# One product and one sum per pair of batches on VectorE, in a graph network's edge loop

### Which function is being tuned?

```python
h = jax.nn.relu(edge_feat @ W1 + b1)
w = (h @ W2 + b2).reshape(e, 4, MUL, MUL)
w_000, w_011, w_101, w_110 = (w[:, 0], w[:, 1], w[:, 2], w[:, 3])
s_e = s[src]
v_e = v[src]
sh0 = edge_sh[:, 0]
sh1 = edge_sh[:, 1:4]
m0 = ALPHA * (jnp.einsum('ei,eio->eo', s_e * sh0[:, None], w_000)
              + C110 * jnp.einsum('eim,em,eio->eo', v_e, sh1, w_110))
m1 = ALPHA * (jnp.einsum('ei,em,eio->eom', s_e, sh1, w_011)
              + jnp.einsum('eim,eio->eom', v_e * sh0[:, None, None], w_101))
out0 = jax.ops.segment_sum(m0, dst, num_segments=n)
out1 = jax.ops.segment_sum(m1.reshape(e, MUL * 3), dst, num_segments=n).reshape(n, MUL, 3)
# then + self interaction, + x, and a layer norm of each node's 32 values
```

### What does the change do?

Before, `messages` multiplies the vectors of its batch by `sh1` into `v_sh1` (4 tiles, 96 elements on each partition) and sums over `m` into the last 8 columns of `inputs`, for every batch. Now an even batch does both for itself and the next one (8 tiles, 192 elements), after waiting for the rows of both, and an odd batch does neither. `inputs` becomes one tensor with both turns and `v_sh1` doubles. The last two batches of the kernel (`tail` is 6) do it each for itself, as before. The number of multiplications and additions is the same.

```diff
--- before.py
+++ after.py
@@ -94,7 +94,7 @@
     nodes_pad = x_cols.shape[1]
     quarter = nodes_pad // QUARTERS
     n_steps = quarter // NODE_STEP
-    assert n_iters >= 4 and n_steps >= 4 and tail >= 2 and 1 <= tail_tiles <= TILES
+    assert n_iters >= 4 and n_steps >= 4 and tail >= 2 and tail % 2 == 0 and 1 <= tail_tiles <= TILES
     assert nodes_pad == QUARTERS * n_steps * NODE_STEP >= n_nodes + WINDOW
     assert X_VEC + S_COL == HALF
     highs = high_consts.shape[1]
@@ -157,8 +157,8 @@
         picked_terms = sb("picked_terms", [P, ROW, highs])
 
         hidden = [sb(f"hidden{s}", [P, 2, P]) for s in range(2)]
-        inputs = [sb(f"inputs{s}", [P, TILES, ROW + MUL]) for s in range(2)]
-        v_sh1 = sb("v_sh1", [P, TILES, 3, MUL])
+        inputs = sb("inputs", [P, 2, TILES, ROW + MUL])
+        v_sh1 = sb("v_sh1", [P, 2 * TILES, 3, MUL])
         prod_s = sb("prod_s", [P, TILES, MUL, MUL])
         sum_s = sb("sum_s", [P, TILES, MUL])
         prod = [sb(f"prod{s}", [P, TILES, BLOCKS, TERMS, MUL]) for s in range(2)]
@@ -557,7 +557,7 @@
                     act.wait_ge(sh_in[u // LOAD], 16 * i + 16)
                 at_least(act, prods_done, UNROLL * i + u - 1)
                 for t in range(n):
-                    op = act.activation(inputs[u % 2][:, t, 0:ROW], rows[:, u, t, :], ACT.Copy,
+                    op = act.activation(inputs[:, u % 2, t, 0:ROW], rows[:, u, t, :], ACT.Copy,
                                         scale=sh_slot[u // LOAD][:, u % LOAD, t, 0:1])
                 op.then_inc(scaled, 1)
 
@@ -704,20 +704,29 @@
                 out=fold_w, in0=fold_sum[:, :].broadcast_to([P, ROW]), scalar=-1.0 / ROW, in1=fold_w,
                 op0=ALU.mult, op1=ALU.add).then_inc(fold_weights, 1)
 
-            def messages(i, u, n, between):
+            def messages(i, u, n, first_of, between):
+
                 g = UNROLL * i + u
                 shv = sh_slot[u // LOAD][:, u % LOAD, 0:n, :]
-                r, y, w, p = (a[:, 0:n] for a in (rows[:, u], inputs[u % 2], w_ps[u % 2], prod[u % 2]))
+                r, y, w, p = (a[:, 0:n] for a in (rows[:, u], inputs[:, u % 2], w_ps[u % 2], prod[u % 2]))
 
                 at_least(dve, msg_ready, g)
-                dve.wait_ge(gathered[u], landed(i, u, n))
-                if is_picked(i, u):
-                    dve.wait_ge(selected, pick_for(i, u))
-                if u % LOAD == 0:
-                    dve.wait_ge(sh_in[u // LOAD], 16 * i + 16)
-                dve.tensor_tensor(v_sh1[:, 0:n, :, :], r[:, :, 0:S_COL].rearrange("p t (m i) -> p t m i", m=3),
-                                  shv[:, :, 1:4].unsqueeze(3).broadcast_to([P, n, 3, MUL]),
-                                  ALU.mult).then_inc(v_sh1_done, 1)
+                if first_of > 0:
+                    for v in range(u, u + first_of):
+                        dve.wait_ge(gathered[v], landed(i, v, n))
+                        if is_picked(i, v):
+                            dve.wait_ge(selected, pick_for(i, v))
+                    if u % LOAD == 0:
+                        dve.wait_ge(sh_in[u // LOAD], 16 * i + 16)
+                    if first_of == 2:
+                        k, r2 = 2 * TILES, rows[:, u:u + 2].rearrange("p b t c -> p (b t) c")
+                        sh2 = sh_slot[u // LOAD][:, u % LOAD:u % LOAD + 2].rearrange("p b t c -> p (b t) c")
+                        to = inputs[:, :, :, B_COL:B_COL + MUL].rearrange("p b t c -> p (b t) c")
+                    else:
+                        k, r2, sh2, to = n, r, shv, y[:, :, B_COL:B_COL + MUL]
+                    dve.tensor_tensor(v_sh1[:, 0:k, :, :], r2[:, :, 0:S_COL].rearrange("p t (m i) -> p t m i", m=3),
+                                      sh2[:, :, 1:4].unsqueeze(3).broadcast_to([P, k, 3, MUL]),
+                                      ALU.mult).then_inc(v_sh1_done, first_of)
 
                 dve.wait_ge(w_ready, g + 1)
                 dve.tensor_tensor(prod_s[:, 0:n, :, :],
@@ -725,9 +734,10 @@
                                   r[:, :, S_COL:ROW].unsqueeze(2).broadcast_to([P, n, MUL, MUL]),
                                   ALU.mult).then_inc(prod_s_done, 1)
 
-                dve.wait_ge(v_sh1_done, g + 1)
-                dve.tensor_reduce(y[:, :, B_COL:B_COL + MUL], v_sh1[:, 0:n, :, :].rearrange("p t m i -> p t i m"),
-                                  AX_X, ALU.add).then_inc(b_done, 1)
+                if first_of > 0:
+                    dve.wait_ge(v_sh1_done, g + first_of)
+                    dve.tensor_reduce(to, v_sh1[:, 0:k, :, :].rearrange("p t m i -> p t i m"),
+                                      AX_X, ALU.add).then_inc(b_done, first_of)
 
                 dve.wait_ge(scaled, g + 1)
                 at_least(dve, scattered, g - 1)
@@ -898,7 +908,9 @@
                             return node
 
                         picks_before(i, u, first, last)
-                        node = messages(i, u, tiles(u, last), between)
+                        paired = not last or u < tail - 2
+                        first_of = 1 if not paired else 2 if u % 2 == 0 else 0
+                        node = messages(i, u, tiles(u, last), first_of, between)
                         if slow:
                             sum_edges(i, u, tiles(u, last))
                         if before and slow:
```

### Where does the old version spend its time?

The page is one execution under the profiler, slowest core; times in us unless marked ns, Lnnn a source line. Parts: engine busy times, 40 slices in busy tenths (PEclk is TensorE's granted clock), DMA queues, the critical chain, the costliest instruction groups (busy, mean ns, idle before and its releaser), DMA issues.

```text
span 3664.9 us, 99635 instructions
## 1 busy us (share of the span) xinstructions
PE 3337.5 (91%) x25837; PEld 1690.2 (46%) x25837; DVE 3300.7 (90%) x8557; ACT 2173.6 (59%) x8626; POOL 2698.4 (74%) x2838
## 2 busy tenths in 40 slices
PE   5999999999999999999999999999999999999997
PEld 2444444444444444444444444444444444444443
DVE  7989998989999999999999999999999999999997
ACT  4656555656565656556556565655656565656565
POOL 7777777777777777777777777777777777777772
PEclk9999999999999999999999999999999999999999
DMA  4111111111111111111111111111111111111111
GB/s 114 32 32 32 32 32 32 32 33 32 32 32 32 32 33 32 32 32 32 32 32 30 32 32 32 32 32 32 32 32 32 32 32 32 32 32 32 32 32 35
DMA packets 222632, 125.39 MB, mean 34 GB/s; under 512 B 147743, under 2 KB 196852, under 8 KB 222196
## 3 DMA queue, kind: packets, MB, share of 16 engines
q0 software_dynamic: 90688, 46.61, 9.5%
q1 hardware_dynamic: 131924, 78.55, 8.3%
HBM read 123.32 MB, written 1.60 MB: 34 GB/s over the span
## 4 chain that ended last, share of the span: by engine, by line
PE 56%; DVE 21%; issue 15%; DVEq 7%; DMA 0%; SPq 0%; ACT 0%; ACTq 0%
PE pick_ps L447 28%; PE hid_ps L408 8%; DVE win_sum L848 7%; PE w_ps L423 7%; PE win_ps L434 6%; DVEq L854 5%; PE win_ps L464 4%; DVE v_sh L718 3%; DVE prod L734 3%; PE w_ps L417 3%; DVE prod L744 2%; DVE rows L796 2%; DVE sum_s L751 1%; DVE prod_s L723 1%; DVE picked_terms L787 1%
## 5 line engine op out<-in xcount | busy, mean ns | idle before, releaser
L390 POOL DMA_INDIRECT rows<-x_rows_dram,src_slot x2834 | 2698.2, 952 | 910.6 <-issue 847.4
L560 ACT ACTIVATE inputs<-rows,sh_slot 128x32 f32<-128x32 f32 x3125 | 744.0, 310 | 479.9 <-DVE rows L796 475.6
L548 ACT ACTIVATE hidden<-hid_ps,b_sb 128x256 f32<-128x256 f32 x782 | 364.0, 465 | 986.8 <-PE hid_ps L408 983.3
L423 PE MATMUL w_ps<-w_sb,hidden 64*128 64x256 f32 x6250 | 804.6, 377 | 0.2
L447 PE MATMUL pick_ps<-x_high,masks 128*128 128x384 bf16 (+1 forms) x2328 | 774.8, 333 | 1.2
L447 PE MATMUL pick_ps<-x_mid,masks 128*128 128x384 bf16 (+1 forms) x2328 | 766.9, 329 | 0.0
L447 PE MATMUL pick_ps<-x_low,masks 128*128 128x384 bf16 (+1 forms) x2328 | 766.9, 329 | 0.0
L734 DVE TENSOR_TENSOR prod<-w_ps,inputs 128x768 f32<-128x768 f32 x782 | 740.0, 946 | 0.0
L567 ACT ACTIVATE dist<-cst,dst_sb 128x32 f32<-128x32 f32 x3125 | 739.2, 310 | 0.0
L434 PE MATMUL win_ps<-prod,onehot 128*32 128x360 f32 x6250 | 637.3, 479 | 10.3 <-DVE prod L754 6.6
L423 PEld LDWEIGHTS w_ps<-w_sb,hidden 64*128 64x128 f32 x6250 | 603.0, 189 | 61.5 <-ACT hidden L548 1.0
(11 more groups left out here) (68 smaller groups left out, 2446.6 us busy)
## 6 DMA issues: line engine op xcount, KB each, us to landing
feat_slot<-feat_dram SPq DMA_DIRECT2D x196, 256.0 KB
rows<-x_rows_dram,src_slot POOLq DMA_INDIRECT x2834, 2.4
node_slot<-pick_keys_dram SPq DMA_DIRECT2D x292, 32.0 KB
sh_slot<-sh_dram SPq DMA_DIRECT2D x196, 32.0 KB
src_slot<-src_dram SPq DMA_DIRECT2D x196, 8.0 KB
y_sb<-x_table_dram SPq DMA_DIRECT2D x1, 1664.0 KB, 11.1
dst_sb<-dst_dram SPq DMA_DIRECT2D x1, 1568.0 KB, 6.7
first_sb<-dst_first_dram SPq DMA_DIRECT2D x1, 1568.0 KB, 10.5
```

The lines of the kernel that those rows point to most:

```text
L390: pool.indirect_dma_start(out=rows[:, u, t, :], out_offset=None, in_=x_rows, in_offset=bass.IndirectOffsetOnAxis(ap=src_slot[u // LOAD][:, ...
L423: mm = pe.matmul(w_ps[u % 2][:, t, :], hidden[u % 2][at:at + HALF, t % 2, :], w2_sb[at:at + HALF, :], start=False, stop=t % 2 == 1 or t == ...
L560: op = act.activation(inputs[u % 2][:, t, 0:ROW], rows[:, u, t, :], ACT.Copy, scale=sh_slot[u // LOAD][:, u % LOAD, t, 0:1])
```

### How long did it take before?

| what | value |
|---|---|
| median of three runs | 3668.43 us |
| profiled execution: its time, its span | 3666.69 us, 3664.9 us |
| busy: TensorE, VectorE, ScalarE, GpSimd | 91%, 90%, 59%, 74% |
| granted TensorE clock, mean | 0.996 |
| chain of waits that ended last | PE 56%, DVE 21%, issue 15%, DVEq 7% |
| PE's waits before the turn (L464), one iteration, batches 1, 3, 5, 7 | 0.88, 0.27, 0.79, 0.84 us |
| the same, batches 2, 4, 6, 0 | none |
| DVE's waits before the accumulation (L862) behind batches 2, 6, 0 | 0.29, 0.36, 0.18 us |
| DVE's waits before the pick's product (L787) ahead of batches 1, 4, 7, 1 | 0.81, 0.39, 0.33, 0.80 us |

### What was expected?

The prediction took TensorE and VectorE, handing over to each other, to set the pace: 1.10 us an iteration, 107 us over 97 iterations, gives 3561 us, plus 9 us allowed for a wait, 3570 us; range 3535 to 3625.

### Faster or slower?

Change in run time: -1.5%.

The changed kernel takes 3612.57 us (median of four runs, 3610.75 to 3613.33) against 3668.1 us before on the same chip: a ratio of 0.9848, interval [0.9831, 0.9865], 55.5 us less.

The account below looks back on a forecast made before the run.

Parts of the forecast that it names:

- Which wait ends: Edge loop, odd batches: TensorE stands still almost only for VectorE's window sum (L464), 393 waits, 274.0 us in all.
- its whole wait: Batch 3, turn of the window: TensorE's wait of 0.27 us was to go entirely.
- The price of the instructions: VectorE's product and sum: odd batch loses 0.34 us, even batch gains about 0.19 us; 0.15 us saved a pair.
- my own 0.9 ns an element: VectorE's product: 249 ns against 184 ns for 72 elements fewer, used to price the even batch's 96 extra elements.
- The sum of one iteration: Eight batches: 0.34 us each from 7 and 1, 0.27 from 3, 0.15 from 4 and 5; 1.10 us in all.
- the allowance: Batches 0 and 2: the product must wait out the pick's sum just ahead of it; 9 us added.
- The swallowing: Even batches 0, 2 and 6: VectorE's waits for the turn (0.18, 0.29, 0.36 us) absorb their added 0.19 us.
- 107 us over 97 iterations: Whole edge loop: 1.10 us an iteration taken off all 97 iterations, giving 3561 us before the allowance.
- The way to the other side: Even batches: lengthening and early row wait stall TensorE, 0.19 us for each of 391 pairs, about 3740 us; slower 0.09.

### Why the prediction held in its direction and its range, and overstated the gain

The main cause of the result: the change shortens the round of VectorE and TensorE from 36.8 to 35.8 us for eight batches, but GpSimd issues 29 gathers of source rows in each round, one every 1.25 to 1.26 us, and can't go round in less than some 36.4 to 36.5 us. GpSimd may be up to eight batches ahead of the engines that use the rows, and for 32 iterations this lead hides the limit (35.77 us each, while the lead falls from 34 to 13.5 us); in the 64 others the kernel runs at GpSimd's pace (36.47 us each). By these paces the change is worth 32 x 1.04 + 64 x 0.33 = 54 us, and 55.5 us were measured (3668.1 to 3612.6 us). With one gather of 29 left out in both kernels the change took 99.8 us off (3667.3 to 3567.5 us), and every iteration took 35.8 us.

- **Which wait ends.** I had said that TensorE stands still only for the window sum in the odd batches, and that the two instructions ahead of that sum are what the wait is made of. That held: in the early part the four waits of an iteration (batches 1, 3, 5 and 7) fell from 0.84, 0.28, 0.80 and 0.84 us to 0.50, 0.09, 0.46 and 0.50 us. Batch 3 was to give its whole wait and gave 0.19 us of it.
- **The price of the instructions.** I took 0.34 us off an odd batch and put 0.19 us on an even one. (By my own 0.9 ns an element, twice 96 elements make 0.17 us and not 0.19; the difference has no weight here.) In the timeline after, the merged product steps by 2011.29 - 2011.02 = 0.27 us and the merged sum by 2011.91 - 2011.63 = 0.28 us, 0.55 us where one batch's had taken 0.34: 0.21 us more, close to the estimate. So merging saves VectorE 2 x 0.34 - 0.55 = 0.13 us a pair. The durations alone (249 ns twice against 361 ns) would have promised 0.14 us for a merged product, but neighbours overlap, and the steps give 2 x 0.17 - 0.27 = 0.07 us. The Trainium skill, Perfetto Trace Analysis, Optimizing Scalar/DVE Operations, states some 60 ns of overhead for a VectorE instruction on SBUF, and about twice that in the profiled duration, since the second half overlaps the next instruction; the 70 ns and 140 ns of this trace are near that. The Trainium skill, VectorE: DVE Perf Modes, in its section on the TRN2 errata, gives (N + 151)/0.96 ns for an fp32 `tensor_tensor`, found exact there at 512 and 2048 elements; an estimate by it for 96 and 192 elements is 257 and 357 ns, and 249 and 361 ns were measured.
- **The sum of one iteration.** I had 1.10 us, or 1.01 with the allowance below, with the extra time of the even batches 0, 2 and 6 swallowed by VectorE's own waits for TensorE. While nothing else held the kernel, the iteration fell from 36.81 to 35.77 us, 1.04 us. The swallowing shows too: with one gather fewer in both kernels, VectorE's waits for the turned window fell from 95.9 to 26.4 us. Moving the work without merging it, also with one gather fewer, still brought 68.9 of the 99.8 us: about two thirds of the gain lie in where the work stands, one third in what is saved.
- **The step that failed: "107 us over 97 iterations".** I multiplied the gain of one iteration by all of them, as if only TensorE and VectorE could set the pace. GpSimd was listed at 74% busy and I left it out. But in the kernel before its gathers already started no closer than 1.25 us apart, with a gap of 0.30 us between two of them whatever the profile named as its end, so of the 1.25 us only 0.94 counted as busy. 29 x 1.25 = 36.25 us was a floor that could be read before the change, 0.55 us under the iteration of 36.8 us, half of what I had forecast to take off. The mean duration is the better number, as some gathers take longer. It was 0.952 us in the kernel before. With the gap of 0.305 us (29.6 us in 97 of them) a gather's mean step is 1.257 us, so the floor was 29 x 1.257 = 36.45 us, which left 0.35 us to gain once the lead was gone; 0.33 us were measured. The result, 3612.6 us, lies in the range given (3535 to 3625) and 43 us above the forecast of 3570 us. That it lies inside is partly luck, as nothing in the forecast stood for GpSimd. With one gather fewer the kernel took 3567.5 us.
- **The allowance.** I had put 9 us on the product's wait for the pick's sum just ahead of it at batches 0 and 2. The changed kernel shows that wait, 26.1 us in all, 97 times: 0.27 us in each batch 0. Batch 2 has 0.13 us more, too short to be marked. That is more idle time than allowed for, yet with one gather fewer the whole gain was still 99.8 us, near the 98 us forecast with the allowance.
- **The way to the other side.** I had feared that the longer even batch and its early wait would make TensorE stand still in even batches. It does, late in the kernel: 1.09 us at batch 4 after VectorE had waited 0.96 us for a gather. But the early wait isn't what costs the rest. With the product and the sum left out of the odd batches, nothing added to the even ones and no early wait, the kernel took 3622.2 us, no less than the changed one, and ScalarE waited for the gathers instead, 1100.3 us in all. When the source is late, removing one place that waits for it only moves the wait.

The Trainium skill, Perfetto Trace Analysis, DMA Instruction — SWDGE (GPSIMD), says that the profiled interval of a transfer that GpSimd issues ends when the descriptors are written, not when the data has moved. The kernel before agrees: a gather takes 0.94 us of GpSimd's time, and 2.4 us at the median from issue to landing.

### What carries over to other kernels?

Before multiplying a gain by the number of iterations, work out for every engine the shortest iteration that it allows, from the mean step from start to start while it doesn't wait (here 29 gathers x 1.257 us = 36.45 us) and not from its busy share (74%); the smallest distance between such a floor and the iteration caps the gain. An engine that runs ahead by a deep buffer hides its floor for as long as its lead lasts: compare an early stretch of the profile with a late one, and if they differ, something is being used up. And when one engine waits for another at one point of a loop, moving work from ahead of that point to where the other engine is the one that waits can bring more than saving it.

### What did the hardware show that I had not expected?

An indirect gather of 128 rows took 0.94 us of GpSimd at the median and 1.25 us from one to the next, before and after the change and with one of 29 left out; the gap between two was never under 0.30 us, whatever preceded it. What fills it no run here shows. While the gathers held the kernel, their mean step was 1.258 us and not 1.25, as some took 1.0 to 1.2 us. Of the 138 gathers over 1.0 us in the changed kernel, 63% ran at the same time as VectorE's instruction that makes the masks of the picks (`masks`, L786), of those under 0.95 us only 16%; in the kernel before it is 69% and 16%. That is a hint; no run here tests it, and the cause is open.
